# Router logits as extra columns of the v and output projections, and GpSimd's order changed

### What does this kernel compute?

```
x  = x + attn(layernorm(x))        # x: (2, 1024, 256)
     # v = xn @ Wv ; g = xn @ Wg + bg ; o = chunked linear attention (chunks of 128)
     # o = layernorm per head(o) ; y = (silu(g) * o) @ Wo
x2n = layernorm(x)
probs = softmax(x2n @ router_w.T)  # 8 experts
w = probs, kept up to a total of 0.9 in descending order
out = x + sum_e w[:, e] * ((silu(x2n @ gate_e.T) * (x2n @ up_e.T)) @ down_e.T)
```

### What does the change do?

Wv and Wo get eight more columns (DX = 264). Those of Wv hold the router weights less their mean over the 256 input features, those of Wo hold Wo times these. The logits are then put together on VectorE: the extra columns of v times the standard deviation of the input row, plus the extra columns of y, times the second norm's reciprocal deviation. `turn_x2`, ScalarE's `take_x2T`, `route` and `take_logits` go. As 264 columns for two sequences don't fit one PSUM bank, v lies in pVY and pZ, y in pVY and pX, the state updates move within pZ, and the counts of kept tokens move from pO to pZ. GpSimd ranks the early tokens as soon as the comparisons are there, ahead of its first gather; in the loop it waits for the earlier scatter before its next gather, no longer after it; scatter 0 goes ahead of gather 3. The diff, cut to its core:

```diff
+        DX = D + E
-        wv = sb("wv", [P, KD, D]); wg = sb("wg", [P, KD, D]); wo = sb("wo", [P, KD, D])
+        wv = sb("wv", [P, KD, DX]); wg = sb("wg", [P, KD, D]); wo = sb("wo", [P, KD, DX])
-        pSlot = pO[:, 0:E * (NT + 1)].rearrange("p (c t) -> p c t", c=E); pList = pZ[:, 0:NT]
+        pSlot = pZ[:, 128:128 + E * (NT + 1)].rearrange("p (c t) -> p c t", c=E); pList = pZ[:, 0:NT]
-        pUpdate = pZ[:, 256:256 + NB * 2 * DV].rearrange("p (b c) -> p b c", b=NB)
-        pLogits = pZ[:, 384:384 + NB * E].rearrange("p (b c) -> p b c", b=NB)
+        pUpdate = pZ[:, 272:272 + NB * 2 * DV].rearrange("p (b c) -> p b c", b=NB)
+        pV = (pVY, pZ); pYStep = (pVY, pX); pYLastStep = (pQK, pGate)
+        pMean = pVY[:, 0:E]; pWoT = pO[:].rearrange("p (k n) -> p k n", k=KD); pWoRw = pZ[:, 400:400 + KD * E].rearrange("p (k c) -> p k c", k=KD)
...
         # GpSimd
             e.tensor_tensor(ties[:, early], ties[:, early], earlier[:].unsqueeze(1).broadcast_to(shape), ALU.mult).then_inc(S["rank_d"], 1)
+            e.wait_ge(S["rank_d"], 3)
+            e.tensor_tensor(ranks_before[:, early], ranks_before[:, early], ties[:, early], ALU.add).then_inc(S["rank_d"], 1)
+            e.wait_ge(S["rank_d"], 4)
+            e.tensor_tensor(ranks_before[:, early], ranks_before[:, early], other, ALU.mult).then_inc(S["rank_d"], 1)
...
             gather(0)
-            e.wait_ge(S["rank_d"], 3)
-            e.wait_ge(S["mean2_d"], NCH)
-            e.tensor_tensor(ranks_before[:, early], ranks_before[:, early], ties[:, early], ALU.add).then_inc(S["rank_d"], 1)
-            e.wait_ge(S["rank_d"], 4)
-            e.tensor_tensor(ranks_before[:, early], ranks_before[:, early], other, ALU.mult).then_inc(S["rank_d"], 1)
-
             gather(1)
...
-            def scatter(b, first=False):
-                if not first:
-                    e.wait_ge(S["scattered"], 32 * b)
-                    e.sem_inc(S["scatter_turn"], 1)
+            def scatter(b):
...
             gather(2)
+            scatter(0)
             gather(3)
-            scatter(0, first=True)
...
             with e.Fori(1, last_block) as b:
+                e.wait_ge(S["scattered"], 32 * b)
+                e.sem_inc(S["scatter_turn"], 1)
                 gather(b + AHEAD)
                 scatter(b)
...
         # ScalarE: weights of the router are loaded before Wv
-                    e.activation(v[:].rearrange("p b n -> p (b n)"), pVY[:], ACT.Copy).then_inc(S["v_d"], 1)
+                    e.activation(v[:, 0, :], pV[0][:, 0:D], ACT.Copy)
+                    e.activation(v[:, 1, :], pV[1][:, 0:D], ACT.Copy).then_inc(S["v_d"], 1)
...
             act_step(-1, False, True, False, scale=(1, stat_parts[1]))
+            e.wait_ge(S["wo_rw_steps"], 1)
+            e.activation(woT[:], pWoT, ACT.Copy).then_inc(S["wo_rw_steps"], 1)
...
         # VectorE
+            def logits_from_x(m):
+                e.wait_ge(S["v_d"], m + 1)
+                e.wait_ge(S["std_d"], std_part(m) + 1)
+                for b in range(NB):
+                    e.tensor_scalar(logits[:, NB * m + b, :], pV[b][:, D:DX], std[:, b, m:m + 1], None, ALU.mult).then_inc(S["lg_x_d"], 1)
+            def logits_from_out(i, y):
+                e.wait_ge(S["lg_x_d"], NB * i + NB)
+                for b in range(NB):
+                    e.tensor_tensor(logits[:, NB * i + b, :], y[b][:, D:DX], logits[:, NB * i + b, :], ALU.add).then_inc(S["lg_y_d"], 1)
+            def scale_logits(i):
+                e.wait_ge(S["rstd2_d"], i + 1)
+                e.wait_ge(S["lg_y_d"], NB * i + NB)
+                c = slice(NB * i, NB * i + NB)
+                e.tensor_tensor(logits[:, c, :], logits[:, c, :], own(rstd2, i)[:].unsqueeze(2).broadcast_to([P, NB, E]), ALU.mult).then_inc(S["lg_d"], 1)
...
                     # last step
                     gate_out()
-                    route_compare(0, ALU.is_gt)
-                    residual(prv, pVY)
-                    residual(n, pQK)
+                    route_keep(0)
+                    residual(prv, pYStep)
+                    logits_from_out(prv, pYStep)
+                    residual(n, pYLastStep)
+                    logits_from_out(n, pYLastStep)
+                    scale_logits(prv)
                     normalise2(prv)
-                    normalise2(n)
+                    scale_logits(n)
+                    route_shift(1)
                     early_weights(0)
...
                     e.tensor_tensor(flat_of(xnT_lo), pEarlyX[:], flat_of(xnT_hi).bitcast(F32), ALU.subtract).then_inc(S["xlo_d"], 1)
-                    route_keep(0)
-                    take_logits(prv)
-                    take_logits(n)
+                    normalise2(n)
...
                     route_compare(0, ALU.is_equal)
-                if finish:
-                    take_logits(prv)
+                    route_compare(0, ALU.is_gt)
+                logits_from_x(nxt)
...
         # TensorE
                 def project_out(i, y):
                     e.wait_ge(S["gated_d"], i + 1)
+                    e.wait_ge(S["wo_rw_steps"], 4)
                     for b in range(NB):
-                        last = proj(y[:, b * D:(b + 1) * D], lambda k: gated[:, k, b * P:(b + 1) * P], lambda k: wo[:, k, :])
+                        if b == 1 and project:
+                            e.wait_ge(S["xnT_lo_d"], n + 1)
+                        last = proj(y[b][:, 0:DX], lambda k: gated[:, k, b * P:(b + 1) * P], lambda k: wo[:, k, :])
...
                     # last step
-                    project_out(prv, pVY)
+                    e.wait_ge(S["out_log_d"], n + 1)
+                    project_out(prv, pYStep)
                     e.wait_ge(S["masked_d"], NB * n + NB)
                     keep_clock(3)
-                    project_out(n, pQK)
-                    keep_clock(14)
-                    e.wait_ge(S["out_log_d"], n + 1)
-                    turn_x2(prv)
+                    project_out(n, pYLastStep)
+                    count_kept(0)
+                    keep_clock(10)
                     turn_early(0, pEarlyX)
-                    e.wait_ge(S["x2nT_d"], prv + 1)
-                    turn_x2(n)
-                    e.wait_ge(S["lists_d"], 1)
-                    route(prv)
+                    keep_clock(3)
                     e.wait_ge(S["xlo_d"], 1)
-                    first_hidden(pG[0], 0, 0, None, (0,))
-                    route(n)
-                    count_kept(0)
-                    first_hidden(pG[0], 0, 0, "g_ps0", (1,))
+                    first_hidden(pG[0], 0, 0, "g_ps0")
...
                 project_k()
+                if not attend:
+                    e.wait_ge(S["w_r"], 16)
+                    proj(pMean, lambda k: mean_mat[:], lambda k: rw_sb[:, k, :]).then_inc(S["wkg_ps"], 1)
...
             pe_step(-1, False, True, False)
+            e.wait_ge(S["w_o"], 16)
+            for kd in range(KD):
+                for ki in range(KD):
+                    last = e.transpose(pWoT[:, kd, ki * P:(ki + 1) * P], wo[:, ki, kd * P:(kd + 1) * P], ident[:])
+            last.then_inc(S["wo_rw_steps"], 1)
             pe_step(0, True, True, False)
-            e.wait_ge(S["w_o"], 16)
-            e.wait_ge(S["w_r"], 16)
+            e.wait_ge(S["wo_rw_steps"], 2)
+            e.wait_ge(S["lg_x_d"], 2 * NB)
+            for ki in range(KD):
+                last = proj(pWoRw[:, ki, :], lambda k: woT[:, k, ki * P:(ki + 1) * P], lambda k: wv[:, k, D:DX])
+            last.then_inc(S["wo_rw_steps"], 1)
             pe_step(1, True, True, True)
```

More of the change, by code:

```diff
@@ L73, in gla_moe_layer @@
         wg_hi = sb("wg_hi", [P, KD, D], F32R); wg_lo = sb("wg_lo", [P, KD, D], F32R)
-        wv_hi = sb("wv_hi", [P, KD, D], F32R); wv_lo = sb("wv_lo", [P, KD, D], F32R)
+        wv_hi = sb("wv_hi", [P, KD, DX], F32R); wv_lo = sb("wv_lo", [P, KD, DX], F32R)
         bias_k = sb("bias_k", [P, 1]); bias_g = sb("bias_g", [P, KD])
         head_means = sb("head_means", [P, KD, H])
-        rw_sb = sb("rw_sb", [P, KD, E])
+        rw_sb = sb("rw_sb", [P, KD, E]); woT = sb("woT", [P, KD, D]); mean_mat = sb("mean_mat", [P, P]); std = sb("std", [P, NB, NCH])
         ident = sb("ident", [P, P]); upto = sb("upto", [P, P])
@@ L92, in gla_moe_layer @@
         out_sq = sb("out_sq", [P, KD, NB * P]); out_rstd = sb("out_rstd", [P, KD, NB * P]); normed = sb("normed", [P, KD, NB * P]); gated = sb("gated", [P, KD, NB * P])
-        x2n = sb("x2n", [P, NB, D]); x2nT = sb("x2nT", [P, KD, NB * P])
+        x2n = sb("x2n", [P, NB, D])
         logits = sb("logits", [P, NT, E])
@@ L152, in gla_moe_layer @@
             "out_sq_d var_ps out_log_d out_rstd_d normed_d gated_d y_ps x2_d "
-            "mean2_d ssq2_d log_var2_d rstd2_d x2n_d x2nT_ps x2nT_d lg_ps lg_d "
+            "mean2_d ssq2_d log_var2_d rstd2_d x2n_d wo_rw_steps std_d lg_x_d lg_y_d lg_d "
             "x2_st xn_st w_st zrow_st "
@@ L291, in _ @@
             e.memset(state[:], 0.0).then_inc(S["const"], 1)
```

(108 more changed lines are left out.)

4 lines of the change are left out of this document (removed).

### What does the profiler show before the change?

The page is one execution under the profiler, slowest core; times in us unless marked ns, Lnnn a source line. Parts: engine busy times, 40 slices in busy tenths (PEclk is TensorE's granted clock), DMA queues, the critical chain, the costliest instruction groups (busy, mean ns, idle before and its releaser), DMA issues.

```text
span 399.8 us, 9072 instructions
## 1 busy us (share of the span) xinstructions
PE 374.4 (94%) x3230; PEld 340.2 (85%) x3231; DVE 274.2 (69%) x610; ACT 206.5 (52%) x436; POOL 149.7 (37%) x139
## 2 busy tenths in 40 slices
PE   6999999999999899859999999999999999999990
PEld 6767777787786789759999999999999999999980
DVE  4799888898798879744776756844684774574430
ACT  3765787787665442234635445444654634643340
POOL 4000000000001512375665665655565564765553
PEclk9999999999999999988999999999999999999995
DMA  5911012310420231042383282383047355343342
GB/s 179 355 39 55 2 57 83 123 53 26 142 94 7 81 84 31 18 69 46 53 218 61 47 224 48 55 225 61 20 71 206 49 130 136 48 64 59 48 63 22
DMA packets 31277, 34.51 MB, mean 86 GB/s; under 512 B 7302, under 2 KB 25424, under 8 KB 31248
## 3 DMA queue, kind: packets, MB, share of 16 engines
q0 software_dynamic: 9792, 13.12, 19.6%
q1 hardware_dynamic: 19472, 19.93, 15.0%
q10 hardware_dynamic: 1984, 1.08, 0.9%
HBM read 23.06 MB, written 11.80 MB: 87 GB/s over the span
## 4 chain that ended last, share of the span: by engine, by line
PE 83%; DVE 5%; issue 4%; ACT 3%; POOL 2%; POOLq 1%; DVEq 0%; ACTq 0%
PE pS L1286 7%; PE pVY L1322 6%; PE pS L1287 6%; PE pS L1288 6%; PE pQG L1286 5%; PE pQG L1287 5%; PE pVY L1324 5%; PE pQG L1288 5%; PE pVY L1323 5%; PE pS L1374 4%; PE pVY L1235 3%; PE pX L1309 2%; PE pQG L1240 2%; PE pO L1442 2%; PE pX L1477 2%
## 5 line engine op out<-in xcount | busy, mean ns | idle before, releaser
L368 POOL DMA_INDIRECT out_dram<-ybuf,idx_s x48 | 80.6, 1680 | 61.0 <-ACT ybuf L619 49.7
L339 POOL DMA_INDIRECT xg<-token_rows,idx_g x54 | 56.7, 1049 | 61.9 <-DVE idx_g L841 41.2
L1322 PE MATMUL pVY<-whi,hhi 128*128 128x256 f32 x192 | 57.2, 298 | 4.2 <-ACT ybuf L619 4.2
L1286 PE MATMUL pS<-xhi,whi 128*128 128x256 f32 x192 | 57.1, 298 | 1.2 <-DVE xlo L851 0.8
L609 ACT ACTIVATE hhi<-masked 128x512 fp32r<-128x512 f32 x49 | 30.9, 630 | 50.6 <-DVE masked L871 49.2
L1287 PE MATMUL pS<-xlo,whi 128*128 128x256 f32 x192 | 54.7, 285 | 0.0
L1288 PE MATMUL pS<-xhi,wlo 128*128 128x256 f32 x192 | 54.6, 284 | 0.0
L1323 PE MATMUL pVY<-wlo,hhi 128*128 128x256 f32 x192 | 54.6, 284 | 0.0
L1324 PE MATMUL pVY<-whi,hlo 128*128 128x256 f32 x192 | 54.6, 284 | 0.0
L1286 PE MATMUL pQG<-xhi,whi 128*128 128x256 f32 x188 | 53.0, 282 | 0.0
L1287 PE MATMUL pQG<-xlo,whi 128*128 128x256 f32 x188 | 52.9, 282 | 0.0
(11 more groups left out here) (303 smaller groups left out, 923.9 us busy)
## 6 DMA issues: line engine op xcount, KB each, us to landing
raw<-in_L_ffn_gate_w_dram SPq DMA_DIRECT2D x8, 512.0 KB, 3.9
raw<-in_L_ffn_up_w_dram SPq DMA_DIRECT2D x8, 512.0 KB, 5.2
raw<-in_L_ffn_down_w_dram SPq DMA_DIRECT2D x8, 512.0 KB, 6.1
out_dram<-x SPq DMA_DIRECT2D x7, 256.0 KB, 2.1
token_rows<-x2n SPq DMA_DIRECT2D x7, 256.0 KB, 2.2
xs<-in_L_attn_x_dram SPq DMA_DIRECT2D x2, 768.0 KB, 7.2
token_rows<-zrow SPq DMA_DIRECT2D x7, 132.0 KB, 6.9
xg<-token_rows,idx_g POOLq DMA_INDIRECT x54, 2.9
```

The lines of the kernel that those rows point to most:

```text
L339: e.indirect_dma_start(out=xg[:, u, :], out_offset=None, in_=rows[:, :], in_offset=bass.IndirectOffsetOnAxis(ap=idx_g[:, u:u + 1], axis=0) ...
L368: e.indirect_dma_start(out=sums[:, :], out_offset=bass.IndirectOffsetOnAxis(ap=idx_s[:, u:u + 1], axis=0), in_=ybuf[:, u * D:(u + 1) * D], ...
L1286: e.matmul(out_c, whi[q][:, w], x_hi[:, x], start=(k == 0), stop=False)
L1322: e.matmul(y, hhi[h][:, x], whi[q][:, w], start=opens, stop=False, skip_group_check=True)
```

### How long did it take before?

| | |
|---|---|
| median of three runs | 400.72 us |
| profiled execution, its own time | 401.95 us |
| its span | 399.8 us |
| PE (TensorE matmul) busy | 374.4 us, 94% |
| PEld (weight load, overlaps PE) busy | 340.2 us, 85% |
| DVE (VectorE) busy | 274.2 us, 69% |
| ACT (ScalarE) busy | 206.5 us, 52% |
| POOL (GpSimd) busy | 149.7 us, 37% |
| share of the chain that ended last | PE 83%, DVE 5%, issue 4%, ACT 3%, POOL 2% |

### What was predicted before the run?

TensorE was taken to bound the attention steps. Gains of 3.9 us in the steps, 3.5 in the last step and 1 at ybuf, less 2.2 at the start, sum to 6.2 us: 394.5 us, range 389.5 to 399.

### What happened to the run time?

Slower: a run takes 0.62% more time than it did.

The changed kernel takes 403.75 us (median of 16 runs, 402.45 to 407.70) against 401.11 us for the kernel before beside it: a ratio of 1.0062, 95% interval 1.0031 to 1.0092. It is slower by some 2.5 us. The profiled execution took 403.45 us, its span 401.7 us.

What follows compares the result with a forecast made beforehand.

Steps and rivals of the forecast that it cites:

- the order of GpSimd's loop: Expert blocks: GpSimd releasing ybuf before its gather takes back perhaps 1 of the 4.2 us that down products wait.
- the start: Before the steps: mean of router weights, turns of Wo, Wo times router, and Wo landing earlier cost 2.2 us.
- The steps: Attention steps: without x2n's turns and the narrow router products TensorE wins 0.65 us a step, 3.9 us over six.
- The limit: Attention steps: the output product waits for VectorE's gated, so only about half of the router products' 0.88 us is won.
- The last step: Last attention step: ranking moved ahead and router products gone, xnT_lo comes sooner; 3.5 us of a possible 5.
- The way to slower: Five small VectorE operations a step make VectorE the bound; with start and early ranking about 403 us; chance of slower 0.06.

### Why was the prediction wrong?

**The main cause.** The kernel was forecast at 394.5 us and took 403.75. Two terms of the sum failed: the order of GpSimd's loop over the expert blocks, which was counted as a gain of 1 us and cost 3, and the start, where the eight extra columns of Wv and Wo are made, sized at 2.2 us, which cost 6.7 in the trace. Each alone is enough to lose the gain: with the loop's old order put back the kernel took 400.52 us, with the product of Wo and the router weights moved to a place where TensorE waits anyway 401.54, with both 395.89, where the kernel before takes 400.8 to 401.1.

**The loop's order was counted as a gain and cost some 3 us.** Waiting for the earlier scatter ahead of the next gather was to release ybuf, the buffer that the scatters read, sooner; what else then stands behind that wait was put at nothing. Putting this one order back, with all else changed, took the kernel from 403.75 to 400.52 us; the order alone, in the old kernel, took 404.47 against 400.81. From the gate products of the fifth block to the end of the span, the four kernels traced with the new order take 212.35 to 215.43 us, the three with the old one 209.21 to 209.40.

The gain at ybuf was there, but the loop didn't bring it. TensorE's wait for ybuf fell from 4.2 to 2.5 us; it stayed at 2.5 with the loop's old order put back, and at 4.2 with the loop's new order alone. By GpSimd's timeline it belongs to another line of the change: the first scatter, now ahead of the fourth gather, started at 163.15 instead of 169.69 us. This was not tried alone. At the end of the wait it was worth 1.0 us, as sized.

What was left out is that a gather can be issued while a scatter is on its way, but not behind a wait for its landing. In the changed kernel, from 232.71 to 242.36 us, gather 2.3 us, scatter 3.5 us and 3.55 us of waiting, with 0.3 us between gather and scatter, make a circle of 9.65 us, where TensorE's block takes 9.40. A block that comes late finds no slack behind it. Gathers come late where weights are loaded: the gather issued at 234.03 us landed 5.94 us later, where 2.8 us is the median, in a stretch in which the DMA engines were 81% busy. VectorE's timeline of the changed kernel shows both arrivals:

```profile
210.62 0.43 DVE L866 COPY xcur<-xg 128x528 f32<-128x528 f32 x1 [2.35 <-DMA xg<-token_rows,idx_g]
...
240.00 0.44 DVE L866 COPY xcur<-xg 128x528 f32<-128x528 f32 x1 [2.02 <-DMA xg<-token_rows,idx_g]
```

xcur, VectorE's copy of the gathered rows, stands ahead of the next block's work in its list, so xlo, the operand that it makes for the gate products, came late and TensorE waited 1.47 us at 218.95 and 1.00 us at 248.17. At the end the order costs again: the scatter of the last full block stands behind one more gather, so the last two scatters start at 391.90 us, behind the queue, where before they waited for ybuf_last and started at 389.83. Of these 2.07 us TensorE's own lateness is 1.31. The gather in front fetches rows that nothing needs: 27 blocks are gathered, but TensorE computes only 25.

"DMA: Bandwidth & Descriptors" of the Trainium skill (section "Anatomy of one DMA — SWDGE (gpsimd) path") puts most of a transfer's fixed cost into the wait for the write's receipt, and has the issuing engine do the waiting for semaphores. With the second, GpSimd's 3.2 to 3.6 us without work between scatter and gather agree; the receipt by itself is not seen in any run here.

**The start was sized at 2.2 us and cost 6.7.** It was priced by its products and by Wo's arrival alone. In the changed kernel the product of Wo and the router weights waits 1.47 us for logits that VectorE computes last in step 0, behind input statistics, and the scores of step 1 begin at 32.11 us for 28.07, 4.0 us late. TensorE's granted clock then fell to 0.50, 1.2 instead of 2.4 GHz, which costs 2.7 us more in step 1. Windows of PE in the changed kernel:

```profile
30.00:31.00 1.00, 0.00 (x0) 1.00 0.00 0
33.00:34.00 1.00, 1.00 (x6) 0.57 0.00 0
34.00:39.00 5.00, 5.00 (x29) 0.50 0.01 3
```

With the product moved into step 0 and the loop's order put back, the scores of step 0 begin at the same time (17.23 for 17.25 us), those of step 1 at 29.59 instead of 32.11, and those of step 2 at 44.44 instead of 49.63: 2.5 us for wait and product, 2.7 us for the step at low clock. That is 5.2 of the 6.7 us; the 1.5 that stay are less than the 2.2 forecast.

In three other variants the clock fell as well, at other places of the start; with the product moved alone it was 0.50 between 21 and 24 us, behind eight narrow products and a wait of 0.25 us, while with both parts put back, and the same list of TensorE, it was 1.00 throughout. What brings it down is not settled; that the start costs this much when it falls is measured. So the worth of moving the product differs: 4.6 us with the loop's old order (400.52 to 395.89), 2.2 without it (403.75 to 401.54). In the traces two things make the difference: with the product moved alone the low clock put step 2 at 46.37 us instead of 44.44, and the loop then lost half of the lead of 2.9 us.

**The steps were right, and sized too low.** A step was to win 0.65 us; it won 0.83 (44.11 to 122.39 us before, 49.63 to 123.76 after, five steps each). The limit, that the output product would wait for VectorE's gated, was named rightly: it waits some 0.3 us in each step.

**The last step was sized at 3.5 us and gave 0.4.** The changed kernel is 1.37 us late at the scores of step 7 and 0.96 us late at the gate products of the second block. x2n did take 0.73 us instead of 3.16, as forecast. But the ranking that GpSimd now does earlier lies beside other work. The timeline of DVE after:

```profile
126.29 1.05 DVE L1033 TENSOR_TENSOR gated<-normed,gate_silu 128x512 f32<-128x512 f32 x1
127.26 1.21 DVE L955 TENSOR_TENSOR masked<-pS,upto 128x1024 f32<-128x1024 f32 x1
...
129.53 1.37 DVE L979 SCALAR_TENSOR_TENSOR sigm<-gate,gate_log 128x512 f32<-128x512 f32 x1
...
136.19 0.69 DVE L1033 TENSOR_TENSOR gated<-normed,gate_silu 128x512 f32<-128x512 f32 x1 [0.85 <-PE pX L1266]
...
140.70 0.73 DVE L799 TENSOR_SCALAR x2n<-x,negmean,rstd 128x256 f32<-128x256 f32 x2
...
143.51 0.69 DVE L1057 TENSOR_TENSOR xnT_lo<-pO,xnT_hi 128x512 fp32r<-128x512 f32 x1
```

gated took 1.05 instead of 0.69 us and sigm 1.37 instead of 0.68; the second gated waited 0.85 us for the output product of chunk 6, which now needs pX and so comes later; and `route_keep`, a piece of the early routing, stands ahead of the residuals. xnT_lo starts at 143.51 us, 19.75 behind the scores of step 7, where it was 18.73; the gain left is that nothing breaks up the first expert product any more. These parts are read from the traces and were not tried one by one.

**The way to slower that was named did not happen.** VectorE was to become the bound by five more small operations a step, with the start's cost and the early ranking on top, at about 403 us. The step got shorter than forecast. The start did cost, and the ranking did slow gated and sigm though not the masks; but the loop, which this way to slower doesn't name, brought 3 us, so that the measured time lies near that figure is chance.

Without the two costs the kernel took 395.89 us against 401.14, 5.2 us less where 6.2 were forecast. That the sums come so near is in part luck. By the traces the last step gave 0.5 of 3.5 us; the five steps gave 4.1 for 3.25, start and step 1 together lost 0.3 for 1.55, and 1.2 us came behind the wait for ybuf, where the granted clock between 180 and 190 us was 1.00 for 0.86 before, which no term of the sum foresaw.

### What carries over to other kernels?

An engine that issues transfers one after the other should issue what is needed soon ahead of any wait for an earlier landing; add up its circle (issue times and the wait for the landing) and hold it against the bottleneck's block before moving a wait. A gain in a wait that one can see (ybuf, 4.2 us) says nothing of what the moved wait then stands in front of, and may come from another line of the same change. A product that runs once at the start is priced by its operands' arrival and by the low clock that can follow (2.7 us here), not by its length alone; here it was better put where TensorE waits anyway.

### What did the runs show of the hardware?

VectorE beside GpSimd's ranking: with both inputs in SBUF, gated took 1.05 instead of 0.69 us and sigm 1.37 instead of 0.68, while the mask, with one input in PSUM, took 1.21 us for 1.22. "SBUF — State Buffer" of the Trainium skill (section "Who interferes with whom") says that a VectorE instruction with two SBUF inputs contends with a GpSimd instruction that reads SBUF, and one with at most one SBUF input outside its fast modes does not; this trace agrees. In the kernel before, the two halves of x2n, a tensor_scalar, took 3.16 us beside the same ranking, and 0.73 us without it. The same section says that a tensor_scalar can enter a mode that takes both ports and contends with GpSimd; no run here shows the mode.

A gather of 128 rows took 2.8 us from issue to landing in the median; one issued beside a load of expert weights took 5.9 us.

TensorE's granted clock at the start fell to 0.50 in the changed kernel and in three of its variants, at 33 to 40, 34 to 38, 22 to 26 and 21 to 25 us, and in one variant not at all, with the same list of TensorE as the last of the three.
